# Projecting every context's keys and values during the recurrence, in a four-layer cross-attention kernel on one core

### What is the reference?

```python
k, v = ctx @ Wk.T + bk, ctx @ Wv.T + bv            # layer 1 (L1) and layer 3 (CA)
k, v = _fq(ctx @ wk, dk, 128.0, 8), _fq(ctx @ wv, dv, 128.0, 8)   # layer 2 (A2), 8-bit
scores = jnp.einsum('bhqd,bhkd->bhqk', q, k) * scale
attn = jax.nn.softmax(scores, axis=-1)
out = jnp.einsum('bhqk,bhkd->bhqd', attn, v)
# layer 0, step t, all 8 sequences: h = silu(h @ A + u[t]); state[t] = h + u[t]
```

### What was edited?

Six contexts, in the order `CONTEXTS`, are projected during the recurrence, one each 12 steps from step 30: two steps take the keys' projection (two lanes each), four the values', in place of the unused matmul. DVE copies each result out of PSUM (`keep`): layer 1 of quad 0 into parts of `K`, layer 1 of quad 1 into new tensors, A2 as bf16 keys and int8 values into new tensors, CA over the weights of layer 0 and over `CX`. The maskings of layer 1 of quad 0 are made during the recurrence too. The other five stand as `masks`, in three instructions (two for keys, each for two lanes, one for values), inside other stages: A2's in the column phase of L1's attention, CA's in that of self-attention, and L1's of quad 1 in the layer-3 feed-forward of quad 0. `KMB_PAIR` and `VB_PAIR` move to other places in the scratch tensors. The addition of inputs to the states is made in three instructions, for steps up to 128, 224 and 256, the first two of which wait for their steps alone. PE's and ACT's `context` are gone.

```diff
+CONTEXTS = [(A_L1, 0), (A_A2, 0), (A_CA, 0), (A_A2, 1), (A_L1, 1), (A_CA, 1)]
...
-def short_attention(e, a):
+def short_attention(e, a, between=lambda i: None):
...
                 e.turn(a, LANES - 1)
             if c == 0 and l:
                 e.sums(a, l - 1)
+        between(l)
...
-def long_attention(e, a):
+def long_attention(e, a, between):
...
             if c == 0 and l:
                 e.sums(a, l - 1)
+        if l:
+            between(l - 1)
...
-def feed_forward(e, name):
+def feed_forward(e, name, between=lambda i: None):
...
         e.inner(name, l, g)
         if i >= 2:
             e.second(name, *blocks[i - 2])
+            between(i - 2)
...
     lockstep(each(e.to_l1))
-    short_attention(e, A_L1)
+    short_attention(e, A_L1, lambda i: e.masks(A_A2, quad, i))
     lockstep(each(e.to_a1))
     long_levels(e, A_A1)
-    lockstep(each(e.to_a2) + [e.context(A_A2, quad)])
+    lockstep(each(e.to_a2))
     short_attention(e, A_A2)
     short_levels(e, A_A2)
     lockstep(each(e.to_f2))
     feed_forward(e, "l2")
     lockstep(each(e.to_sa))
-    long_attention(e, A_SA)
-    lockstep(each(e.to_ca) + [e.context(A_CA, quad)])
+    long_attention(e, A_SA, lambda i: e.masks(A_CA, quad, i))
+    lockstep(each(e.to_ca))
     short_attention(e, A_CA)
     lockstep(each(e.to_f3))
-    feed_forward(e, "l3")
-    lockstep(each(e.to_end) + ([e.context(A_L1, quad + 1)] if quad + 1 < QUADS else []))
+    feed_forward(e, "l3", lambda i: e.masks(A_L1, quad + 1, i) if quad + 1 < QUADS else None)
+    lockstep(each(e.to_end))
...
-        KLB, KLI = K[:, 0, :].bitcast(BF16)[:, 0:S], K[:, 1, :].bitcast(I8)[:, 0:S]
-        VLI = K[:, 2, :].bitcast(I8)[:, 0:2 * S]
+        KLI = K[:, 1, :].bitcast(I8)[:, 0:S]
+        VL = K[:, 2:4, :].rearrange("p l s -> p (l s)")
+        KEPT_K, KEPT_V = sb("KEPT_K", [P, S]), sb("KEPT_V", [P, LANES * D])
+        KEPT_KB, KEPT_VI = sb("KEPT_KB", [P, QUADS, S], BF16), sb("KEPT_VI", [P, QUADS, LANES * D], I8)
...
-        KMB_PAIR = R3[:, 3584:4608].bitcast(BF16).rearrange("p (l c) -> p l c", l=LANES)
+        KMB_PAIR = R3[:, 4608:5632].bitcast(BF16).rearrange("p (l c) -> p l c", l=LANES)
         VB_WIDE = R3[:, 0:512].rearrange("p (l c) -> p l c", l=LANES)
-        VB_PAIR = R3[:, 5760:6784].rearrange("p (l c) -> p l c", l=LANES)
+        VB_PAIR = R2[:, 2048:3072].rearrange("p (l c) -> p l c", l=LANES)
...
+        def kept(a, q):
+
+            if a.quant:
+                return KEPT_KB[:, q, :], KEPT_VI[:, q, :]
+            if a is A_CA:
+
+                return W[:, q * S:(q + 1) * S], CX[:, LANES * q:LANES * q + LANES, :].rearrange("p l c -> p (l c)")
+            return (KEPT_K[:, :], KEPT_V[:, :]) if q else (KL, VL)
...
-            first_context = 180
+            first_context, spacing = 30, 12
             for t in range(1, S):
                 pe.wait_ge(stepped, t)
                 mm(RING[t // 128][0:NS, (t % 128) * B:(t % 128) * B + B], at, H[:, t - 1, :],
                    start=False, stop=(t % 64 == 63), skip_group_check=True).then_inc(scanned, 1)
-                if t == first_context:
-                    pe.wait_ge(x_folded, 3)
-                    claim([4], "kread", ALL)
-                    proj(BANK[0], w("l1_k"), CX[:, 0:LANES, 0:C], ALL)
-                elif first_context < t <= first_context + LANES:
-                    l = t - first_context - 1
-                    if l == 0:
-                        claim([7], "vb", ALL)
-                    last = mm(BANK[3][:, l * D:(l + 1) * D], CX[:, l, :], w("l1_v"), start=True, stop=True)
-                    if l == LANES - 1:
+                n, i = divmod(t - first_context, spacing)
+                if 0 <= n < len(CONTEXTS) and i < 2 + LANES:
+                    a, q = CONTEXTS[n]
+                    if n == i == 0:
+                        pe.wait_ge(x_folded, 3)
+                    if i == 0:
+                        claim([4], "kread", ALL)
+                    if i == 2:
+                        claim([7], "kept", ALL)
+                    if i < 2:
+                        last = mm(BANK[0][:, i * 2 * C:(i + 1) * 2 * C], w(a.name + "_k"),
+                                  CX[:, LANES * q + 2 * i:LANES * q + 2 * i + 2, 0:C], start=True, stop=True)
+                    else:
+                        last = mm(BANK[3][:, (i - 2) * D:(i - 1) * D], CX[:, LANES * q + i - 2, :], w(a.name + "_v"), start=True, stop=True)
+                    if i in (1, 1 + LANES):
                         last.then_inc(*sig["proj"].one(ALL))
                 else:
                     mm(BANK[1][:, :], c["eye"], CB[:, 0:512], start=True, stop=True)
-            pe.wait_ge(states, 1)
+            pe.wait_ge(states, 3)
...
+            def masked_keys(dst, src, heads, n, lanes):
+
+                n_lanes = lanes.stop - lanes.start
+                return v.tensor_tensor(dst[:, lanes].rearrange("p l (h k) -> p l h k", k=C),
+                                       src.rearrange("p (l o k) -> p l o k", l=LANES, o=1)[:, lanes].broadcast_to([P, n_lanes, n, C]),
+                                       heads[:, 0:n].rearrange("p (o h k) -> p o h k", o=1, k=1).broadcast_to([P, n_lanes, n, C]),
+                                       ALU.mult)
+
+            def masked_pairs(dst, src):
+                return v.tensor_tensor(dst.rearrange("p l (m z c) -> p (l m) z c", z=2, c=32),
+                                       src.rearrange("p (m o c) -> p m o c", o=1, c=32).broadcast_to([P, 4 * LANES, 2, 32]),
+                                       f["ones_pair"].rearrange("p (o z c) -> p o z c", o=1, z=2).broadcast_to([P, 4 * LANES, 2, 32]),
+                                       ALU.mult)
+
+            def masks(a, q, i):
+                keys, values = kept(a, q)
+                if i == 0 and a is A_CA:
+                    for l in range(LANES):
+                        for _ in range(2):
+                            last = sig["returned"].next("dve", l)
+                    dve.wait_ge(*last)
+                if i < 2:
+                    last = masked_keys(KMB_PAIR if a.quant else KM, keys, f["heads16"], 8, slice(2 * i, 2 * i + 2))
+                    if i:
+                        last.then_inc(*sig["keys2" if a.quant else "km"].one(ALL))
+                elif i == 2:
+                    masked_pairs(VQ_PAIR if a.quant else VB_PAIR, values).then_inc(*sig["values2" if a.quant else "vb_pair"].one(ALL))
...
-            def context(a, q, keys_at=aux(0), values_at=aux(1)):
-                yield
+            def keep(a, q):
+                keys, values = kept(a, q)
                 dve.wait_ge(*sig["proj"].next("dve", ALL))
                 if a.quant:
-                    v.tensor_scalar(KLI, keys_at[:, 0:S], rstep("k2"), None, ALU.mult).then_inc(*sig["kread"].one(ALL))
+                    v.tensor_scalar(KLI, BANK[0][:, 0:S], rstep("k2"), None, ALU.mult).then_inc(*sig["kread"].one(ALL))
                 else:
-                    plus(KL, keys_at[:, 0:S], vec(a.name + "_bk"), "kread", ALL)
+                    plus(keys, BANK[0][:, 0:S], vec(a.name + "_bk"), "kread", ALL)
                 dve.wait_ge(*sig["proj"].next("dve", ALL))
                 if a.quant:
-                    v.tensor_scalar(VLI, values_at[:, :], rstep("v2"), None, ALU.mult).then_inc(*sig["vread"].one(ALL))
+                    v.tensor_scalar(values, BANK[3][:, :], rstep("v2"), None, ALU.mult).then_inc(*sig["kept"].one(ALL))
                     dve.wait_ge(*sig["kread"].last())
-                    v.tensor_copy(KLB, KLI).then_inc(*sig["klb"].one(ALL))
+                    v.tensor_copy(keys, KLI).then_inc(*sig["klb"].one(ALL))
                 else:
-                    masked_pairs(VB_PAIR, values_at, "vb")
-                yield
-                if a.quant:
-                    dve.wait_ge(*sig["klb"].last())
-                    masked_keys(KMB_PAIR, KLB, f["heads16"], 8, "km")
-                    dve.wait_ge(*sig["vread"].last())
-                    masked_pairs(VQ_PAIR, VLI, "vq")
-                else:
-                    dve.wait_ge(*sig["kread"].last())
-                    masked_keys(KM, KL, f["heads16"], 8, "km")
-                yield
+                    v.tensor_copy(values, BANK[3][:, :]).then_inc(*sig["kept"].one(ALL))
...
-            for _ in context(A_L1, 0, BANK[0], BANK[3]):
-                pass
-            dve.wait_ge(stepped, S)
-            v.tensor_tensor(H[:, :, :], H[:, :, :], U[:, 1:S + 1, :], ALU.add).then_inc(states, 1)
-            dve.wait_ge(states, 1)
+            for a, q in CONTEXTS:
+                keep(a, q)
+            dve.wait_ge(*sig["klb"].last())
+            dve.wait_ge(*sig["kept"].last())
+            for i in range(3):
+                masks(A_L1, 0, i)
+            for done, upto in ((0, 128), (128, 224), (224, S)):
+                if upto < S:
+                    dve.wait_ge(scanned, upto)
+                dve.wait_ge(stepped, upto)
```

(37 more changed lines are left out.)

### What does the profiler show before the change?

One profiled execution on the slowest core, in us unless ns is written; L12 is line 12 of the kernel. 1 busy time (PEld: TensorE's weight loads), 2 busy tenths in 40 slices (PEclk: granted clock), 3 DMA queues, 4 the chain that ended last, 5 costly groups with the idle time before them and its releaser, 6 DMA issues.

```text
span 1183.0 us, 19870 instructions
## 1 busy us (share of the span) xinstructions
PE 964.6 (82%) x8618; PEld 594.9 (50%) x8618; DVE 568.2 (48%) x929; ACT 578.9 (49%) x1097; POOL 9.6 (1%) x16
## 2 busy tenths in 40 slices
PE   4979999999777776786789799956776588689897
PEld 3555555544543333475556375532344266556456
DVE  2463200105387856436820626377865554860523
ACT  2334233331645773645567252463777355557354
POOL 3000000000000000000000000000000000000000
PEclk9899999999868997899799998977999799799999
DMA  8200000000000000000000000000000000000000
GB/s 218 69 1 1 1 1 1 1 1 1 1 1 2 1 1 1 1 1 1 1 3 2 1 1 19 1 1 1 1 1 1 1 1 1 1 2 2 1 1 18
DMA packets 13445, 10.77 MB, mean 9 GB/s; under 512 B 11120, under 2 KB 12272, under 8 KB 12976
## 3 DMA queue, kind: packets, MB, share of 16 engines
q1 hardware_dynamic: 13360, 9.50, 2.9%
HBM read 8.45 MB, written 1.05 MB: 8 GB/s over the span
## 4 chain that ended last, share of the span: by engine, by line
PE 59%; DVE 26%; ACT 13%; issue 1%; DMA 1%; SPq 0%; DVEq 0%; ACTq 0%
DVE MX L1680 11%; PE BANKS L989 10%; PE BANKS L1181 7%; PE RING L1167 5%; PE RING L1118 4%; PE RING L957 4%; ACT R L1396 3%; PE RING L892 3%; DVE R L1727 3%; ACT R L1382 2%; PE BANKS L669 2%; PE BANKS L1132 2%; PE RING L676 2%; PE RING L1065 2%; PE RING L836 2%; PE BANKS L671 2%
## 5 line engine op out<-in xcount | busy, mean ns | idle before, releaser
L1680 DVE TENSOR_REDUCE MX<-RING 128x4 f32<-128x1024 f32 (+2 forms) x176 | 200.0, 1169 | 28.1 <-PE RING L836 14.3
L1356 ACT ACTIVATE R<-RING 128x1024 f32<-128x1024 f32 (+1 forms) x112 | 104.5, 961 | 177.4 <-PE RING L962 150.4
L892 PE MATMUL RING<-R,Q 64*128 64x512 f32 (+2 forms) x320 | 80.5, 563 | 46.9 <-DVE MX L1680 32.0
L1717 DVE TENSOR_TENSOR ON<-BANKS,RS 128x256 f32<-128x256 f32 x32 | 13.6, 425 | 185.2 <-ACT RS L1363 185.2
L1181 PE MATMUL BANKS<-CB 128*128 128x512 bf16 x250 | 97.4, 390 | 0.0
L989 PE MATMUL BANKS<-R 128*32 128x256 f32 (+1 forms) x1152 | 82.9, 366 | 14.9 <-ACT R L1396 10.7
L957 PE MATMUL RING<-Q,R 64*128 64x256 f32 (+1 forms) x552 | 85.9, 367 | 9.0 <-ACT R L1382 3.7
L1432 ACT ACTIVATE HALVES<-RING 64x8 f32<-64x8 f32 x255 | 43.7, 171 | 98.9 <-PE RING L1167 98.9
L1167 PEld LDWEIGHTS RING<-HALVES,NW 64*64 64x64 f32 x510 | 47.9, 131 | 59.7 <-ACT HALVES L1432 58.8
L1382 ACT ACTIVATE R<-RING,QSC 128x1024 f32<-128x1024 f32 x42 | 46.6, 1110 | 56.0 <-PE RING L962 55.7
L1167 PE MATMUL RING<-HALVES,NW 64*64 64x8 f32 x510 | 70.9, 210 | 0.0
(11 more groups left out here) (236 smaller groups left out, 1591.3 us busy)
## 6 DMA issues: line engine op xcount, KB each, us to landing
W<-in_weights SPq DMA_DIRECT2D x1, 1920.0 KB, 7.5
XS<-in_xT SPq DMA_DIRECT2D x1, 1024.0 KB, 6.8
R<-in_maskT SPq DMA_DIRECT2D x2, 512.0 KB, 7.8
out<-XS SPq DMA_DIRECT2D x8, 128.0 KB, 2.0
CF<-in_cf SPq DMA_DIRECT2D x1, 855.5 KB, 5.5
W<-in_weights SPq DMA_DIRECT2D x1, 768.0 KB, 9.7
CB<-in_cb SPq DMA_DIRECT2D x1, 712.0 KB, 8.3
CX<-in_ctxT SPq DMA_DIRECT2D x2, 256.0 KB, 4.0
```

The lines of the kernel that those rows point to most:

```text
L892: last = mm(dst, q[side, t * P:(t + 1) * P], km[side, g * 512:g * 512 + n], start=True, stop=not a.mask)
L1356: fn(to, of, ACT.Exp, scale=scale_of(a, a.groups[gi])).then_inc(*sig["exp"].one(l))
L1680: v.tensor_reduce(dst, src, AX.X, ALU.max).then_inc(*sig["rowmax"].one(l))
```

### How long did it take before?

| | us |
|---|---|
| time, median of 3 (lowest to highest) | 1191.81 (1188.03 to 1194.77) |
| profiled execution, its own time | 1184.89 |
| profiled execution, span | 1183.0 |
| PE busy | 964.6 (82%) |
| PEld busy | 594.9 (50%) |
| DVE busy | 568.2 (48%) |
| ACT busy | 578.9 (49%) |
| mean granted TensorE clock | 0.923 |

### What happened to the run time?

The kernel now needs 4.5% more time.

The changed kernel takes 1244.91 us, median of 4 (1243.10 to 1246.65), against 1190.84 us for the kernel before (4 runs): a ratio of 1.045, with an interval of 1.042 to 1.049. It is slower by 54 us. The profiled execution took 1246.65 us, its span is 1244.9 us, and the mean granted TensorE clock is 0.844, where it was 0.923. The profiled execution of the kernel before, 1184.89 us, was 6 us quicker than the median of its runs, so the two profiles lie 62 us apart and not 54.

The account below looks back on a forecast made before the run. Where the change acts, DVE was taken to bound the kernel. Gains of 2 x 4.8 + 2 x 3.8 + 3.7 + 2.0 = 22.9 us, less 2.8, took 1191.8 to about 1172 us, range 1164 to 1180.

Parts of the forecast that it names:

- 31 x 0.09 = 2.8 us: Recurrence: 36 projection steps in place of 5, each 0.63 us against 0.54 for a plain one, add 2.8 us.
- The other side: Self-attention's column phases of both quads, 92 us at clock 1.00, falling to 0.78: 26 us more, about 1198 us; slower 0.03.
- The two transitions into CA: Transitions into CA: same pattern and maskings as into A2 but no cast; each loses 3.8 us.
- The end of quad 0: End of quad 0: expected to lose 3.7 us.
- The states' addition: Addition of inputs to the states: 2.28 us for 256 steps, about 0.3 left for 32; a gain of 2.0 us.
- The transitions into A2: Two transitions into A2: no wait for DVE's maskings and earlier normalisations; each loses 4.8 us.
- the second part: Transition into A2: queries' read-out no longer waits for DVE's two maskings, 2.28 and 1.22 us; some 3.3 us.
- 1.4 less was expected: Ahead of A2: DVE's four normalisations no longer wait while DVE reads the context's projections; 1.45 us.

### Why was the prediction wrong?

**The main cause, which the prediction did not have.** The prediction priced a projection step in the recurrence at 0.63 us in place of 0.54, both read at full TensorE clock, and took 31 x 0.09 = 2.8 us for the 31 more such steps. That step failed: it took the unused matmul for free filler and gave its absence no effect on the clock. The recurrence went from 137.5 to 212.1 us, 74.6 more. The change puts six steps in a row without the unused 128x512 matmul; at the first such group the granted clock fell from 1.00 to 0.50 (2.4 to 1.2 GHz) and stayed there to the end of the recurrence. At 0.50 a plain step takes 0.17 + 0.68 = 0.85 us and a projection step 0.17 + 0.86 = 1.03. The 189 plain steps behind the fall at 0.31 more and 33 projection steps at 0.49 more make 75 us.

**What shows it.** With six unused matmuls taken from the kernel before and nothing else changed, it took 1253.4 us beside 1188.1. With the changed kernel's own instructions, but each projection step followed by five plain ones, it took 1172.2 us in place of 1244.9, and the clock was 1.00 from the first projection to the end of the recurrence. With the unused matmul kept beside each projection it took 1182.2 us. With 40 unused matmuls in a row behind the last projection the clock came back, and the time was 1211.6 us. With the keys in one matmul of 256 columns, and so five projection steps in each twelve, the clock stayed at 1.00, and the time was 1177.6 us. What in the group of six tips the clock is open: in the changed kernel it fell in the fourth of the six steps, so neither the fifth nor the sixth was needed.

**What was read wrongly.** The matmul between the steps was taken for filler that could be replaced. In the kernel before, the five projection steps at 180 to 184 stood at clock 1.00, and the prediction extended that price to six groups of six. Its rows were both of the full clock and could not show the other one. The Trainium skill, page TensorE: Matmul & The Clock Gate, section "What's actually happening", puts it so: "the default state is throttled, and activity releases the throttle." The traces agree: 0.50 behind six empty steps, 1.00 again behind 40 matmuls in a row. The same page's table under "Why this matters for your kernels" warns of idle gaps between bursts of matmuls. Here PE was never idle for more than about 0.3 us at a time in the steps that lost the clock, and the clock fell all the same.

**The other side was named, but in the wrong place.** The prediction did name a lower granted clock as the strongest way to a slower kernel, for which it gave 3 in 100 in all, and put it in self-attention's column phases, because they would get denser. Those phases stayed at 1.00 with the maskings inside them. The clock fell in the recurrence, where the unused matmuls were taken out.

**The gain was right in kind and too large in size.** 22.9 us were expected from the transitions and the addition of inputs to states, and 2.8 us of cost, so 20.1 net. With the projection steps set singly the time was 1172.2 us. That this is the number forecast is luck: the kernel before took 1188.1 us beside these runs, where the forecast started from 1191.8, and the gain was 15.9 us. In the profiles, one execution of each kernel:

- The recurrence with single projection steps took 139.9 us, 2.4 more than before; 2.8 had been expected.
- From the recurrence's last step to the end the changed kernel took 904.7 us and the one with single steps 905.2, against 921.2: a gain of 16.0 to 16.5, not 22.9. Even that is uncertain by some 3 us. The kernel before with six steps left empty, whose instructions behind the recurrence are those of the kernel before, took 918.5 there, because layer 2's self-attention of quad 0 took 131.8 us in it and 134.8 in the kernel before, with the clock at other levels on the way.
- The two transitions into CA gave what was expected. Between the normalisation ahead of layer 2's feed-forward and that of CA it took 142.8 and 142.7 us before and 140.9 and 141.1 after; from there to the next one 41.4 before and 39.3 after. That is some 3.9 us for each, 3.8 expected.
- The end of quad 0 gave 2.8 us (27.9 + 45.0 to 26.3 + 43.8, up to the first work behind layer 1's attention of quad 1), 3.7 expected. The states' addition gave 1.9 with single steps, 2.0 expected. In the changed kernel that gain was 0.5, as layer 1's attention of quad 0 began at half clock.
- The transitions into A2 fell short: 4.8 us each expected. Both parts of it are there at first: DVE's normalisations begin 0.44 us behind ACT's, where it was 1.82, and DVE's first row maximum comes 4.7 us behind them, where it was 8.0. Then about half of the second part was lost. Near the end of A2 the clock read 0.56 and 0.59 in two stretches of 2 us in quad 0 of the changed kernel and 0.70 and 0.50 in quad 1, and likewise with single steps, where it was 1.00 before; from normalisation to normalisation the stage went from 52.7 to 51.0 us in quad 0, and from 52.7 to 51.5 in quad 1. Ahead of it, layer 2's self-attention of quad 1 took 133.6 us against 133.0, where 1.4 less was expected. Why was not tried.

**Left open.** The recurrence began 3.8 us later in the changed kernel, though nothing ahead of it was changed. Of that, 3.3 us lie behind layer 0's last normalisation, at about 110 us, where its clock was 0.50 at 120 to 123 us and that of the kernel before 1.00. The kernel before with six steps left empty began 2.2 us late with 1.00 there; its clock was 0.50 from 80 to 90 us, where that of the kernel before was so only from 87 to 90. The variants of the change began 3.7 to 5.2 us late. What decides where the clock dips in this stretch was not tried.

### What carries over to other kernels?

A matmul whose result nobody reads, placed in the gaps of a serial loop, is a component with a duty: before replacing it, look at how many steps in a row go without it, and read the granted clock there, not PE's busy time. Spread such replacements singly, or keep the matmul beside them; here the same instructions took 1244.9 us in groups of six and 1172.2 us one by one. A price read at full clock holds only while the clock does, so a forecast for such a loop needs both prices (0.54 and 0.85 us here) and a word on what would bring the second one. And a loop that has lost its clock may not win it back by itself: one gapless row of matmuls did.

### What did the runs show of the hardware beyond that?

- The recurrence is stable at either clock. Plain steps kept 1.00 for 137 us in the kernel before and 0.50 for more than 100 us behind the last projection in the changed one, with the same instructions.
- Ahead of the fall in the kernel with six empty steps, PE was busy for 0.48 of each microsecond, and the fall came in the last of them. Ahead of the fall in the changed kernel stood steps with short f32 matmuls and their weight loads, and it came in the fourth, though the profile calls PE busy for the whole of them. The busy share of PE therefore doesn't tell whether the clock will hold.
- With its waits for DVE taken out, the stage of A2 showed a dip of the clock near its end that it had not had before, in both quads, in all five kernels with the change (grouped and single steps alike) and in neither of the two without it. The stage came out 1.6 to 2.1 us short of the 3.3 that the maskings had given. That the dip accounts for this, and that the missing waits cause the dip, is only argued.
